# Eight-bit FFN weights read as they arrive, and another order of work in the first pair of row tiles of the second batch

### Which function is being tuned?

```python
# x: (2, 1024, 2048), ctx: (2, 2048, 2048), kernel: (2048, 2048) of zeros and ones
def xattn(x1, x2):                       # 8-bit quantized product
    fq = lambda x, s, z: (clip(round(x / s + z), 0, 255) - z) * s
    return matmul(fq(x1, x1_scale, x1_zp), fq(x2, x2_scale, x2_zp))
def ffn(x, kernel, scale):
    n = round(2048 * 0.8)
    x_ei = concatenate([x[..., :n], -4 * x[..., n:]], axis=-1)
    return scale * einsum('bsi,if->bsf', x_ei, kernel.astype(x_ei.dtype))
x = x + tanh(g_xattn) * xattn(layernorm(x), ctx)
x = x + tanh(g_ffn) * ffn(layernorm(x), kernel, scale)
```

### What was edited?

The FFN weights stay as the bytes that arrived: a byte of value 1, read as an eight-bit float, is the smallest such number, 2^-9. ScalarE's sixteen conversions and their semaphore go, TensorE waits for the two loads instead, and the scale of the converted combinations and of the result follows. In batch two's first pair the operand buffers become three (the third lies in the part of `A2` that the last chunk of the quantized product has used), and the orders of ScalarE, VectorE and GpSimd are written out anew: the second weight combination is converted ahead of the first operand, the packing of the last combination moves ahead, the conversion of the last combination (`T4W`) moves from between the two copies of the first product to behind the last operand, and VectorE takes `carry_2(0)` ahead of the statistics of tile 3 and of the next pair's operands.

```diff
--- before.py
+++ after.py
@@ -39,7 +39,7 @@
     INH = -4.0
     EPS = 1e-5
     HS = 128.0
-    KWS = 2.0 ** -6
+    KWS = 2.0 ** -9
     TB = 16
     H = D // 2
     HU = H // P
@@ -119,7 +119,9 @@
         s_temp = a1_flat[:, 2 * D:4 * D].bitcast(F32).rearrange("p (i n) -> p i n", n=H)
         norm = stage[:, :, :, :].rearrange("p s a n -> p (s a n)").rearrange("p (i n) -> p i n", n=H)
         hls = [hl[:, :, :, :].rearrange("p a h n -> p (a h n)").rearrange("p (h n) -> p h n", n=H),
-               cq_near[:, :, :, :].rearrange("p s a n -> p (s a n)").bitcast(F16).rearrange("p (h n) -> p h n", n=H)]
+               cq_near[:, :, :, :].rearrange("p s a n -> p (s a n)").bitcast(F16).rearrange("p (h n) -> p h n", n=H),
+               A2[:, 1].rearrange("p t n -> p (t n)")[:, 3 * D:4 * D].bitcast(F16).rearrange("p (h n) -> p h n", n=H)]
+        HLS = len(hls)
 
 
 
@@ -161,7 +163,6 @@
         recip_ready = sem("recip_ready")
         center_ready = sem("center_ready")
         par_ready = sem("par_ready")
-        kw_ready = sem("kw_ready")
 
         c_scaled = sem("c_scaled")
         a2_first = sem("a2_first")
@@ -201,7 +202,7 @@
         s_src = sem("s_src")
         s_hi = sem("s_hi")
         s_lo = sem("s_lo")
-        s_turned = [sem(f"s_turned{i}") for i in range(2)]
+        s_turned = [sem(f"s_turned{i}") for i in range(3)]
         s_ready = sem("s_ready")
         s_copied = sem("s_copied")
         s_taken = sem("s_taken")
@@ -448,7 +449,7 @@
                     sp.wait_ge(s_ready, 2 * (n - SLOTS) + 2)
                 sp.wait_ge(s_lo, n + 1)
                 sp.dma_start_transpose(ring[n % SLOTS].rearrange("p (t c) -> p t c", c=P),
-                                       hls[n % 2].rearrange("p h n -> p (h n)")).then_inc(s_turned[n % 2], 16)
+                                       hls[n % HLS].rearrange("p h n -> p (h n)")).then_inc(s_turned[n % HLS], 16)
 
             def store_half(m, cols, done, by=s_taken):
 
@@ -476,7 +477,7 @@
         @block.gpsimd
         def _(pool):
             nc.gpsimd.memset(ones[:, :], 1.0).then_inc(const_ready, 1)
-            for i, v in enumerate((EPS, -0.5, HS, HS * INH, -HS, -HS * INH, -TB * KWS / 8)):
+            for i, v in enumerate((EPS, -0.5, HS, HS * INH, -HS, -HS * INH, -TB * KWS)):
                 nc.gpsimd.memset(pcon[:, i:i + 1], v).then_inc(const_ready, 1)
             nc.gpsimd.memset(ident, 1.0).then_inc(const_step, 1)
             pool.wait_ge(const_step, 1)
@@ -567,17 +568,19 @@
                 xs = X[:, 2 * i + r, c:c + W]
                 gt(xs, xs, u_temp(kind, j), ALU.add).then_inc(s_added, 1)
 
-            for T in range(3):
+            for T in range(2):
                 rstd2(MT + T, T % 2, at + 4 * T)
             for i in range(PAIRS):
                 for j in range(2):
                     pool.wait_ge(s_copied, 2 * i + j + 1)
                     add(i, "X11", 1, j)
                 if i == 0:
-                    rstd2(MT + 3, 1, at + 4 * 3)
+                    rstd2(MT + 2, 0, at + 4 * 2)
                 for j in range(2):
                     pool.wait_ge(s_taken, after_take(i, "U2", j))
                     add(i, "X12", 2, j)
+                if i == 0:
+                    rstd2(MT + 3, 1, at + 4 * 3)
                 if i < PAIRS - 2:
                     rstd2(MT + 2 * i + 4, 0, at + 4 * (2 * i + 4))
                 for j in range(2):
@@ -682,13 +685,6 @@
                                                     ACT.Identity, bias=w2[:, p, 4 + k:5 + k],
                                                     scale=w2[:, p, 2 + k:3 + k])
                 last.then_inc(hi_ready, 1)
-
-            def convert_kw(*tiles):
-
-                for t in tiles:
-                    act.wait_ge(kw_in[t // KH], 16)
-                    nc.scalar.activation(KW[:, t, :], kw_u8[:, t, :], ACT.Copy, scale=KWS,
-                                         saturate=False).then_inc(kw_ready, 1)
 
             scale(0, 1)
             nc.scalar.activation(par[:, TA:TF + 1], par[:, GA:GF + 1], ACT.Tanh).then_inc(tanh_ready, 1)
@@ -705,10 +701,8 @@
                 tile_center(L)
             scale(*range(16, 28))
             quantized(3)
-            convert_kw(*range(0, KT - 4))
             for q in range(NC):
                 hi(0, 0, q, 0)
-                convert_kw(KT - 4 + q)
             hi(0, 1, 0, 1)
 
             def split_steps(b, m, s, q):
@@ -751,15 +745,15 @@
 
                 for h in parts:
                     nc.scalar.activation(dst[:, 2 * h:2 * h + 2], src[:, 2 * h:2 * h + 2], ACT.Identity,
-                                         bias=pcon[:, 6:7], scale=KWS / 8, saturate=False).then_inc(t_ready, 1)
+                                         bias=pcon[:, 6:7], scale=KWS, saturate=False).then_inc(t_ready, 1)
 
             def operand_hi(n):
 
                 i, k = divmod(n, NOP)
                 act.wait_ge(s_src, src_of(i, OPERANDS[k]))
-                if n >= 2:
-                    act.wait_ge(s_turned[n % 2], 16 * (n // 2))
-                nc.scalar.activation(hls[n % 2][:, 0], source(k), ACT.Copy).then_inc(s_hi, 1)
+                if n >= HLS:
+                    act.wait_ge(s_turned[n % HLS], 16 * (n // HLS))
+                nc.scalar.activation(hls[n % HLS][:, 0], source(k), ACT.Copy).then_inc(s_hi, 1)
 
             def copy_first(i, j):
 
@@ -778,25 +772,27 @@
             act.wait_ge(y_ready, a2_users_done(6))
             act.wait_ge(*summed_up(6))
             t_convert(T1W, words[1], *every)
+            t_convert(T3W, words[2], *every)
             act.wait_ge(*a2(2 * NC * NG))
             operand_hi(0)
-            t_convert(T3W, words[2], *every)
             operand_hi(1)
             act.wait_ge(t_packed, 7)
             t_convert(kw_all[:, 0:KH, H:D], words[0], *every)
-            for n in range(2, NOP - 1):
-                operand_hi(n)
-            act.wait_ge(y_ready, a2_users_done(7))
-            for i in range(PAIRS):
+            operand_hi(2)
+            operand_hi(3)
+            copy_first(0, 0)
+            operand_hi(4)
+            copy_first(0, 1)
+            operand_hi(5)
+            operand_hi(6)
+            t_convert(T4W, words[3], *every)
+            for k in range(NOP):
+                operand_hi(NOP + k)
+            for i in range(1, PAIRS):
                 for k in range(NOP):
                     if k < 2:
                         copy_first(i, k)
-                    if i == 0 and k < 2:
-                        t_convert(T4W, words[3], 2 * k, 2 * k + 1)
-                    if i == 0 and k == 1:
-                        operand_hi(NOP - 1)
-                        operand_hi(NOP)
-                    if i < PAIRS - 1 and (i or k):
+                    if i < PAIRS - 1:
                         operand_hi((i + 1) * NOP + k)
 
 
@@ -901,7 +897,7 @@
                         pe.wait_ge(s_taken, after_take(i0, ("X11", "U2", "X22a", "U3", "X12", "X21")[k0 - 1], j))
                 if i == 0 and k in (2, 3, 4, 6):
                     pe.wait_ge(t_ready, {2: 12, 3: 4, 4: 8, 6: 16}[k])
-                pe.wait_ge(s_turned[n % 2], 16 * (n // 2 + 1))
+                pe.wait_ge(s_turned[n % HLS], 16 * (n // HLS + 1))
                 moved = ring[n % SLOTS].rearrange("p (h t c) -> p h t c", h=2, c=P)
                 for t in range(HU):
                     for h in range(2):
@@ -924,7 +920,8 @@
                         pe.wait_ge(y_taken, m * NC + (g2(b, 0, q) - 3))
                         if q == 0 and s == 0:
                             if b == 0:
-                                pe.wait_ge(kw_ready, KT)
+                                for i in kw_in:
+                                    pe.wait_ge(i, 16)
                         elif q == 0:
 
                             for i in (NC - 2, NC - 1):
@@ -1366,7 +1363,7 @@
             def operand_lo(n):
 
                 dve.wait_ge(s_hi, n + 1)
-                tt(hls[n % 2][:, 1], source(n % NOP), hls[n % 2][:, 0], ALU.subtract).then_inc(s_lo, 1)
+                tt(hls[n % HLS][:, 1], source(n % NOP), hls[n % HLS][:, 0], ALU.subtract).then_inc(s_lo, 1)
 
             def take(i, j, k, r, h):
 
@@ -1423,15 +1420,15 @@
             def first_pair(m):
                 if 1 <= m <= 2:
                     stats2(1, m - 1, m - 1)
+                if m == 3:
+                    normalize(0, 0)
                 if m == 4:
-                    normalize(0, 0)
+                    operand_lo(0)
+                    pack_t(5)
                 if m == 5:
-                    operand_lo(0)
+                    pack_t(6)
+                    operand_lo(1)
                 if m == 6:
-                    pack_t(5)
-                    pack_t(6)
-                if m == 7:
-                    operand_lo(1)
                     normalize(0, 1)
 
             groups(1, NC - 1, range(MT), first_pair)
@@ -1442,22 +1439,38 @@
             operand_lo(4)
             fourth_sum(0)
             operand_lo(5)
-            stats2(1, 2, 0)
```

(29 more changed lines are left out.)

### What did one profiled run look like?

One profiled execution on the slowest core, in us unless ns is written; L12 is line 12 of the kernel. 1 busy time (PEld: TensorE's weight loads), 2 busy tenths in 40 slices (PEclk: granted clock), 3 DMA queues, 4 the chain that ended last, 5 costly groups with the idle time before them and its releaser, 6 DMA issues.

```text
span 694.1 us, 8845 instructions
## 1 busy us (share of the span) xinstructions
PE 666.9 (96%) x3210; PEld 309.2 (45%) x3210; DVE 429.5 (62%) x700; ACT 280.8 (40%) x295; POOL 105.7 (15%) x214
## 2 busy tenths in 40 slices
PE   3789999999999999999999999999998999999997
PEld 3534444444444444444444444444443444444443
DVE  4887258587356655655324459959748898965122
ACT  5664469567343253442104254734762211311000
POOL 1361000010000101111000000001021634413121
PEclk9899999999999999999999999999999999999999
DMA  8999945026394784776641556000264476665203
GB/s 306 401 329 243 327 155 210 0 47 150 93 257 110 173 235 93 210 173 169 135 144 32 151 176 204 1 1 14 49 121 92 92 205 125 141 167 127 85 1 121
DMA packets 144406, 101.71 MB, mean 147 GB/s; under 512 B 121584, under 2 KB 121584, under 8 KB 140400
## 3 DMA queue, kind: packets, MB, share of 16 engines
q1 hardware_dynamic: 144224, 101.21, 54.8%
q10 hardware_dynamic: 144, 0.00, 0.0%
HBM read 54.53 MB, written 16.78 MB: 103 GB/s over the span
## 4 chain that ended last, share of the span: by engine, by line
PE 83%; DMA 5%; ACT 4%; DVE 4%; issue 2%; SPq 1%; POOL 0%; DVEq 0%; ACTq 0%; POOLq 0%
PE Y L851 32%; PE Y L824 27%; PE corr L908 12%; PE Y L908 10%; DMA KW<-in_ctx 2%; DMA stage<-in_ctx 2%; PE corr L840 2%; ACT A L753 1%; ACT A1T L753 1%; DVE bn L992 1%; ACT KW L753 1%; SPq L335 1%; DMA A1T<-hl 1%; ACT hl L762 1%; DVE hl L1369 1%
## 5 line engine op out<-in xcount | busy, mean ns | idle before, releaser
L824 PE MATMUL Y<-A,A1T 128*128 128x512 bf16 x1024 | 222.8, 379 | 1.5 <-DVE A1T L1178 1.5
L851 PE MATMUL Y<-KW,XT 128*128 128x512 fp8e4 x1024 | 221.7, 379 | 0.0
L824 PEld LDWEIGHTS Y<-A,A1T 128*128 128x128 bf16 x1024 | 100.2, 98 | 122.1 <-issue 1.9
L851 PEld LDWEIGHTS Y<-KW,XT 128*128 128x128 f16 x1024 | 99.0, 98 | 119.0
L992 DVE BATCH_NORM_STATS2 bn<-X 128x6 f32<-128x512 f32 (+1 forms) x128 | 78.9, 678 | 1.5 <-issue 1.3
L664 ACT ACTIVATE a<-uq,par 128x512 bf16<-128x512 uint8 x32 | 23.0, 720 | 125.4 <-DVE uq L1028 120.1
L1127 DVE SCALAR_TENSOR_TENSOR X<-Y,par,X 128x512 f32<-128x512 f32 (+1 forms) x32 | 24.0, 751 | 77.9 <-PE Y L851 77.8
L1120 DVE SCALAR_TENSOR_TENSOR X<-Y,par,X 128x512 f32<-128x512 f32 x64 | 47.3, 745 | 30.7 <-PE Y L824 30.7
L614 ACT ACTIVATE cq<-stage,par 128x1024 uint8<-128x1024 f32 x44 | 52.3, 1227 | 21.5 <-DVE A L1062 14.8
L568 POOL TENSOR_TENSOR X<-X,A 128x512 f32<-128x512 f32 x32 | 45.1, 1427 | 88.8 <-DVE A L1382 72.4
L515 POOL TENSOR_TENSOR w<-mv,par 128x1 f32<-128x1 f32 x16 | 5.2, 323 | 312.0 <-DVE mv L996 312.0
(11 more groups left out here) (106 smaller groups left out, 626.9 us busy)
## 6 DMA issues: line engine op xcount, KB each, us to landing
stage<-in_ctx SPq DMA_DIRECT2D x48, 512.0 KB, 6.2
X<-in_x SPq DMA_DIRECT2D x16, 1024.0 KB, 7.5
out<-X SPq DMA_DIRECT2D x15, 1024.0 KB, 5.3
KW<-in_ctx SPq DMA_DIRECT2D x16, 512.0 KB, 9.4
KW<-in_L_ffn_kernel SPq DMA_DIRECT2D x2, 2048.0 KB, 10.3
XT<-hl SPq DMA_TRANSPOSE x39, 3.6
A1T<-a SPq DMA_TRANSPOSE x32, 3.8
out<-X SPq DMA_DIRECT2D x1, 512.0 KB, 2.6
```

The lines of the kernel that those rows point to most:

```text
L824: last = nc.tensor.matmul(Y[y % 4][:, :], A1T[:, t, m, :], A2[:, C % 2, t, :], start=(t == 0), stop=(t == KT - 1))
L851: last = nc.tensor.matmul(Y[q % 4][:, :], XT[:, p, t // UK, h, t % UK, :], KW[:, t, q * W:(q + 1) * W], start=(t == 0 and h == 0), stop=(t ...
```

### How long did it take before?

| what | value |
|---|---|
| median of 3 executions | 700.18 us (698.11 to 700.28) |
| the profiled execution: time, span | 695.78 us, 694.1 us |
| granted TensorE clock, mean | 0.995 of full speed |
| TensorE matmul busy | 666.9 us (96% of the span) |
| VectorE, ScalarE, GpSimd busy | 429.5, 280.8, 105.7 us |
| TensorE busy in 0 to 43.5 us | 25.30 us |
| TensorE busy in 43.5 to 491.2 us | 447.70 us (all of it) |
| TensorE busy in 491.2 to 538.0 us | 41.80 us |
| TensorE busy in 538.0 to 594.0 us | 55.87 us |
| VectorE busy in 491.2 to 538.0, 538.0 to 594.0 us | 33.18, 50.22 us |

### What was expected?

The prediction took TensorE to bound the kernel, so only its waits counted: 1.27, 0.55 and 3.32 us in batch two's first FFN pair, 5.1 us off 700.18, about 695.0; it predicted 694.9 us, range 691.5 to 698.0.

### What happened to the run time?

New time over old: 0.9899, so faster.

The kernel after takes 692.48 us (median of 4, 691.72 to 693.59) against 700.09 us before (median of 4, 698.11 to 700.28). The ratio is 0.9899, with a 95% interval of 0.9875 to 0.9923: 7.6 us, or 1.0%, faster.

A forecast was written before the change was run, and what follows sets the result against it.

The forecast's parts named there:

- Dropping the conversions: ScalarE's weight conversions, 29.3 us beside TensorE's quantized product: removal worth nothing, as batch one's FFN products had 0.0 us idle before them.
- A matmul was assumed to take as long on the raw bytes: TensorE's products that read the FFN weights: a matmul takes as long on raw bytes as on converted ones.
- Three waits, 5.1 us: TensorE in batch two's first FFN pair: waits of 1.27, 0.55 and 3.32 us all go, nothing comes back.
- The long wait: TensorE's 3.32 us for a bank VectorE's carry of the third product frees late; the carry, moved ahead, removes it.
- The first two waits: TensorE's 1.27 and 0.55 us for second and third operands: go as the second conversion, 7.66 us, fills ScalarE's 9.28 us gap.
- The strongest way to the other side: ScalarE's second conversion starts late, pushes the first operand by up to 7.7 us; about 702 us; chance of slower 0.04.

### Why was the prediction right in its time and partly wrong in its reasons?

The forecast was 694.9 us, from 5.1 us of waits that go; measured were 692.48 us, 7.6 us less than before. The main cause of the measured 7.6 us: with the new order of the first pair, TensorE no longer waits there, and its clock no longer falls behind the longest of these waits. With the old order and the weights left as bytes, the trace shows three waits that cost 5.6 us and a lower clock behind the last of them that cost 1.6 us, together 7.2 us. With the new order alone, the conversions kept, the kernel took 691.5 us, a ratio of 0.987; with the bytes alone and the old order 698.8 us, a ratio of 0.998 whose interval (0.9954 to 1.0005) includes no change.

The 5.6 us are the firmer part. On one chip the kernel before ran 16 times: the four executions with a mean granted clock of 0.995 took 695.65 to 697.65 us, one at 0.992 took 697.85, and the eleven at 0.990 or below 698.34 to 701.74. The new order with the conversions kept took 689.92 to 691.51 us in its three executions at 0.994 and 0.995. Between the medians at a like clock lie 5.8 us, about what the waits cost; the rest of the gain goes with the clock. How much of that rest stands behind the long wait, and how much in the opening (up to 60 us), these mean clocks do not separate.

- **Dropping the conversions was said to be worth nothing.** Right: ScalarE lost 29.3 us of work and the kernel nothing that can be told from zero (0.2% with the old order, within the noise; with the new order the kernel that kept the conversions was no slower). TensorE had no idle time before the products that read those weights. In the first trace this is one figure, the 0.0 behind the bar of the product's group.
- **A matmul was assumed to take as long on the raw bytes.** Right: 379 ns on both. By the Trainium skill, page "TensorE: Matmul & The Clock Gate", section "Weight-path perf modes — Fast Weight Load (FWL) and DoubleRow", eight-bit operands without DoubleRow (a mode that puts two eight-bit weights into a cell, and that this kernel does not use) run at the speed of bf16, since each cell does one element a cycle whatever its width. The traces agree: the bf16 matmuls of the kernel before also take 379 ns.
- **Three waits, 5.1 us, were to go, with nothing in return.** Right that all go and none comes. The term was mis-sized twice. The idle times that the timeline prints add up to 5.1 us, but the starts of the products, which are what the kernel pays, were apart by 5.6 us more than without waits: each printed idle time leaves out 0.16 us, as a product's printed length is 7.07 us and the next one starts after 6.91. And a wait was priced at its own length. With one idle stretch of 3.2 us put back into the new kernel, the product behind it ran at a granted clock of 0.57 over its first 4 us, a mix of the two levels 1.2 and 2.4 GHz, and took 1.7 us longer. The profile of the kernel before could not show this: its one execution had no fall of the clock behind the same wait, and none between 43.5 and 60 us, where every other trace has one. It took 695.78 us, and the waits read from it were taken off a median of 700.18, so what made the slower executions slower was in no term of the sum.
- **The long wait was put down to the place of VectorE's carry,** the step that frees the bank TensorE waits for. Wrong. Moving only the carry ahead turned the wait of 3.3 us into one of 2.15 us at the next product, with the lower clock behind it, and gave 0.3% (ratio 0.9970, 0.9941 to 0.9999). Putting the carry back to its late place in the new kernel brought no wait at all, in its one execution of 691.63 us. What held VectorE up was ScalarE: it converted the last weight combination, 7.8 us, ahead of the high half of the pair's last operand, and VectorE stood idle for 5.7 us waiting for that half. So the trace of the kernel before had it:

```profile
511.99 3.88 ACT L753 ACTIVATE A1T<-XT,par 128x2048 fp8e4<-128x2048 uint8 x2
...
516.34 3.88 ACT L753 ACTIVATE A1T<-XT,par 128x2048 fp8e4<-128x2048 uint8 x2
...
520.13 1.04 ACT L762 ACTIVATE hl<-stage 128x1024 f16<-128x1024 f32 x1
521.20 1.23 DVE L1369 TENSOR_TENSOR hl<-stage,hl 128x1024 f16<-128x1024 f32 x1 [5.74 <-ACT hl L762]
```

Moving only this conversion behind the operand cut the wait from 3.3 to 0.85 us and gave 0.5% (ratio 0.9948, 0.9925 to 0.9971). The rest of that wait went with some other part of the new order: with everything new but the carry, no wait was left. Which part does it (the third operand buffer, the earlier packing and conversions, or GpSimd's and the statistics' new places) was not separated. That the long wait went as forecast was luck: the same edit also moved the conversion, of which the forecast said nothing.
- **The first two waits were to go because the second conversion fills ScalarE's gap.** It does fill it: the two conversions run in one stretch of 15.25 us, and both waits are gone. The trace of the kernel before shows the chain: VectorE's packing of the last combination waits 3.77 us for the second conversion, and behind the packing stand the second operand's low half and the third conversion, and behind that the third operand's high half.

```profile
488.96 1.23 DVE L1315 TENSOR_SCALAR XT<-KW 128x4096 uint16<-128x4096 uint16 x1 [3.77 <-ACT A L753]
492.55 7.68 ACT L753 ACTIVATE KW<-KW,par 128x2048 fp8e4<-128x2048 uint8 x4 [2.75 <-DVE XT L1317]
493.75 1.22 DVE L1369 TENSOR_TENSOR cq<-stage,cq 128x1024 f16<-128x1024 f32 x1
500.13 1.04 ACT L762 ACTIVATE hl<-A1T 128x1024 f16<-128x1024 f32 x1
```

In the kernel after the packing does not wait. But that this one move, rather than the other moves ahead of the first product, removes both waits is argued from the chain and was not tried alone.
- **The strongest way to the other side, the second conversion pushing the first operand back**, did not happen. On ScalarE the margin was small: the conversions ended 0.4 us before the first operand was ready to be taken. Before TensorE it was larger: the operand's transpose was issued at 485.24 us and landed 4.3 us later, and the product that reads it started at 494.06, an estimated 4.5 us to spare.

About 0.4 us of the measured 7.6 is left over beside the 7.2 of the one trace; the interval of the ratio spans 3.4 us, so nothing needs to be made of it.

The Trainium skill, page "TensorE: Matmul & The Clock Gate", section "Why this matters for your kernels", advises against idle gaps beyond a certain length between bursts of matmuls in the middle of a kernel, since the clock then goes back to its lower level. The traces here agree in part. Behind gaps of 3.33, 3.20 and 2.15 us the product was 1.6 to 1.7 us longer at a granted clock of 0.57 to 0.59, and behind one of 3.32 us it was not, so the fall comes in some traces and not in others.

### What carries over to other kernels?

When TensorE waits for a bank or an operand, look past the engine that releases it to that engine's own idle time: here VectorE's line showed 5.7 us of waiting for ScalarE, and moving one ScalarE conversion cut the wait from 3.3 to 0.85 us, while moving VectorE's late step shifted it to the next product. Price a wait by the distance between the starts of the work on either side, and add what the work behind it can lose in clock. Compare the profiled execution's time with the median, and the granted clock of equal stretches, before comparing two profiled spans: here one stretch at full clock hid 3.0 us, so that the spans differed by 2.7 us instead of 5.7.

### What did the runs show of the hardware?

- Behind an idle stretch of TensorE of 2.15 us in the middle of dense work, the granted clock fell to 0.57 over the next 4 us, and the product there took 8.76 us instead of 7.07. Behind stretches of 0.85 and 1.28 us it did not fall; behind 3.33 and 3.20 us it fell (0.59 and 0.57), and behind 3.32 us it did not.
- The granted clock in the stretch after the opening (43.5 to 60 us) was anything from 0.82 to 1.00 in kernels whose TensorE program is the same up to there, worth up to 3.0 us of the span.
- Matmuls that read weights as eight-bit floats of 0 and 2^-9, the smallest size, take the same 379 ns as with floats of 0 and 2^-6.
